# Softmax reciprocals in their own step, paired q and k tails, and probabilities scaled a head at a time

### What is the reference?

```python
emb = einsum('blk,ek->ble', patchify(x), W) + b         # 36 patches and a class token
h = concat([concat([cls, emb]) + pos_emb, txt], axis=1)  # (32, 165, 192)
q, k, v = split(layernorm(h) @ W_qkv + b_qkv, 3)         # each 8 x 192
attn = softmax(q @ k.T) / sqrt(192)                      # 8 heads, 165 x 165
h = h + (attn @ v) @ W_proj + b_proj
z = layernorm(h)
top_p, top_i = top_k(softmax(z @ gate_w.T), 2)
buf = scatter(z, expert and rank, where rank < capacity) # dropped beyond it
y = buf + (silu(g) * u) @ w2   where g, u = split(rms(2 * buf) * norm_w @ w13, 2)
out = h + sum over k of weight * y[expert and rank]
```

### What was edited?

The reciprocal of head s is one instruction for both halves of the tokens, in step s (heads 0 and 1 aside) and not in step s+1 behind the next max; ScalarE signals once per head, behind both exponentials. GpSimd scales both halves of a head in two instructions, not four, and signals once; TensorE waits for the whole head ahead of its four transposes. The statistics of the sequence after next go from step 4 to step 8, and parts of the expert choice move one step up. The last 64 of the 192 columns of q and k, for which each bank held one head's in either half of the partitions, are laid out so that two banks together give two neighbouring heads in each half: ScalarE and VectorE take them in two instructions for two banks, not four. The counting of the experts goes ahead of the first q product, and the seventh v product from step 10 to between q and k. The first scores of the next turn stand after 28, not 26, of the projection's passes.

```diff
# the ring's order
-                uses += [v[s - 4]] if s >= 4 and leads else []
-            uses += q[0:1] if leads else []
-            uses += routing[2:] if follows else []
-            uses += q[1:] + k + v[7:] if leads else []
-            return uses + y[1:]
+                uses += [v[s - 4]] if 4 <= s < 10 and leads else []
+            if not leads:
+                return uses + routing[2:] + y[1:]
+            return uses + (routing[2:] if follows else []) + q + v[6:7] + k + v[7:] + y[1:]
...
# GpSimd
             def normed(g, i):
 
+                pool.wait_ge(inv_ready, i * HEADS + (g + 1))
                 if g >= 2 or not (isinstance(i, int) and i == 0):
                     pool.wait_ge(probs_t_full, i * HEADS + (g - 1))
-                for t in range(2):
-                    pool.wait_ge(inv_ready, i * (2 * HEADS) + (2 * g + t + 1))
-                    inv = row_inv[:, g, t:t + 1]
-                    main, rest = probs[:, g % 3, t, 0:KEYS], probs[:, g % 3, t, KEYS:]
-                    thrice = probs_n[:, g % 2, t, KEYS:KEYS + 3 * REST].rearrange("p (n s) -> p n s", n=3)
-                    nc.gpsimd.tensor_tensor(probs_n[:, g % 2, t, 0:KEYS], main, inv.to_broadcast([T0, KEYS]), ALU.mult)
-                    nc.gpsimd.tensor_tensor(thrice, rest.unsqueeze(1).to_broadcast([T0, 3, REST]),
-                                            inv.unsqueeze(2).to_broadcast([T0, 3, REST]), ALU.mult).then_inc(probs_ready, 1)
+                inv = row_inv[:, g, :].unsqueeze(2)
+                rest = probs_n[:, g % 2, :, KEYS:KEYS + 3 * REST].rearrange("p t (n s) -> p t n s", n=3)
+                nc.gpsimd.tensor_tensor(probs_n[:, g % 2, :, 0:KEYS], probs[:, g % 3, :, 0:KEYS], inv.to_broadcast([T0, 2, KEYS]), ALU.mult)
+                nc.gpsimd.tensor_tensor(rest, probs[:, g % 3, :, KEYS:].unsqueeze(2).to_broadcast([T0, 2, 3, REST]),
+                                        inv.unsqueeze(3).to_broadcast([T0, 2, 3, REST]), ALU.mult).then_inc(probs_ready, 1)
...
# ScalarE
             def qk_high(i, part, kind, n):
...
+                last = nc.scalar.copy(by_token(main)[:, :, 2 * n:2 * n + 2], src[:, 0:S, :])
+                if n % 2:
+                    a.wait_ge(main_low, (0 if part == "before" else i * 4 + 4) + 2 * (kind == "k") + n // 2 + 1)
+                    ends = tail_banks(part, kind, n)
+                    for half in range(2):
+                        js = slice(2 * (n - 1) + 2 * half, 2 * (n - 1) + 2 * half + 2)
+                        last = nc.scalar.copy(by_token(pair)[0:64, :, js], ends[64 * half:64 * half + 64])
+                last.then_inc(ring_act, 1)
...
# VectorE
             def qk_low(i, part, kind, n):
...
+                last = nc.vector.tensor_tensor(by_token(lm)[:, :, js], src[:, 0:S, :], by_token(hm)[:, :, js].bitcast(F32), ALU.subtract)
+                if n % 2 == 0:
+                    last.then_inc(main_low, 1)
+                else:
+                    ends = tail_banks(part, kind, n)
+                    for half in range(2):
+                        js = slice(2 * (n - 1) + 2 * half, 2 * (n - 1) + 2 * half + 2)
+                        dst = by_token(q_l1)[0:64, :, js] if kind == "q" else by_token(pair)[64:128, :, js]
+                        last = nc.vector.tensor_tensor(dst, ends[64 * half:64 * half + 64], by_token(pair)[0:64, :, js].bitcast(F32), ALU.subtract)
+                    last.then_inc(ring_dve, 2)
...
             def invs(i, g):
-                for t in range(2):
-                    v.wait_ge(exp_done, i * (2 * HEADS) + (2 * g + t + 1))
-                    nc.vector.reciprocal(row_inv[:, g, t:t + 1], row_sum[:, g, t:t + 1]).then_inc(inv_ready, 1)
+                v.wait_ge(exp_done, i * HEADS + (g + 1))
+                nc.vector.reciprocal(row_inv[:, g, :], row_sum[:, g, :]).then_inc(inv_ready, 1)
...
                     if s < HEADS:
                         maxes(i, s)
-                    if s <= HEADS:
-                        invs(i, s - 1)
+                    if s == 2:
+                        invs(i, 1)
                     if s == 2 and leads:
                         xt_low(i, part)
                     if s < HEADS + 2:
                         probs_t_l(i, s - 2)
+                    if s < HEADS:
+                        invs(i, s)
...
-                    if s == 4 and two_follow:
+                    if s == 8 and two_follow:
                         ln1_stat(i + 2)
...
# TensorE
-                for t in range(2):
-                    pe.wait_ge(probs_ready, i * (2 * HEADS) + (2 * g + t + 1))
-                    for part in range(2):
+                pe.wait_ge(probs_ready, i * HEADS + (g + 1))
+                for part in range(2):
+                    for t in range(2):
...
-                if leads:
-                    qk(i, part, "q", 0)
                 if follows:
                     counting(part, i, i - 1)
...
-                for n in range(1, 4):
+                for n in range(4):
                     qk(i, part, "q", n)
+                v_product(i, part, 6)
                 for n in range(4):
                     qk(i, part, "k", n)
                 v_product(i, part, 7)
```

More of the change, by code:

```diff
@@ L79, in turn @@
                 uses += y[0:1] if s == 9 else []
-                uses += [v[s - 4]] if s >= 4 and leads else []
-            uses += q[0:1] if leads else []
-            uses += routing[2:] if follows else []
-            uses += q[1:] + k + v[7:] if leads else []
-            return uses + y[1:]
+                uses += [v[s - 4]] if 4 <= s < 10 and leads else []
+            if not leads:
+                return uses + routing[2:] + y[1:]
+            return uses + (routing[2:] if follows else []) + q + v[6:7] + k + v[7:] + y[1:]
         self.lists = {
-            "before": xt + v[:4] + q + k + v[4:],
+            "before": xt + v[:4] + q + v[4:5] + k + v[5:],
             "first": turn(False, True),
@@ L159, in sem @@
             return persistent.enter_context(nc.semaphore(name))
-        bank = [persistent.enter_context(nc.psum_tensor(f"bank{n}", [128, 512], F32)) for n in range(8)]
-        ring = bank[:GB]
+        ring_banks = persistent.enter_context(nc.psum_tensor("ring_banks", [128, GB, 512], F32))
+        ring = [ring_banks[:, n, :] for n in range(GB)]
+        bank = ring + [persistent.enter_context(nc.psum_tensor(f"bank{n}", [128, 512], F32)) for n in range(GB, 8)]
         score_bank = bank[5:7]
@@ L336, in build @@
         q_doubled = sem("q_doubled")
+        main_low = sem("main_low")
         o_doubled = [sem(f"o_doubled{t}") for t in range(2)]
@@ L415, in pieces @@
             both = lambda t: t.rearrange("p n (k d) -> p n k d", k=2)
-            return [(both(dst[:, :, 0:256]), src[:, :, :, 0:128]), (both(dst[:, :, 256:]), src[:, :, :, 128:D])]
+            four = lambda t: t.rearrange("p (g b) c -> p g b c", b=2)
+            tails_ = src.rearrange("p n k d -> p (n k) d").rearrange("p (g h b) d -> p g h b d", h=2, b=2)
+            return [(both(dst[:, :, 0:256]), src[:, :, :, 0:128])] + [
+                (four(dst)[:, :, b, 256:].rearrange("p g (h d) -> p g h d", h=2), tails_[:, :, :, b, 128:D]) for b in range(2)]
         def runs_of(g):
@@ L452, in ring_bank, with tail_banks @@
             return ring[(begin + uses.lists[part].index(name)) % GB]
+        def tail_banks(part, kind, n):
+            begin = {"before": 0, "first": uses.size("before")}.get(part, uses.size("before") + uses.size("first"))
+            first = (begin + uses.lists[part].index((kind, n - 1))) % GB
+            assert first + 1 < GB
+            return ring_banks[:, first:first + 2, 2 * SP:2 * SP + S].rearrange("p k s -> p s k")
         def carried(eng, row, carrier):
@@ L525, in _ @@
             sp.dma_start(bias_raw[0:paired, 0:256].rearrange("n (k d) -> n k d", k=2), pairs[:, :, 0:128]).then_inc(bias_loaded, 16)
-            sp.dma_start(bias_raw[0:paired, 256:].rearrange("n (k d) -> n k d", k=2), pairs[:, :, 128:D]).then_inc(bias_loaded, 16)
+            for b in range(2):
+                ends = b_qkv[0:2 * W].rearrange("(g h b d) -> g h b d", h=2, b=2, d=D)[:, :, b, 128:D]
+                sp.dma_start(bias_raw[b:paired:2, 256:].rearrange("n (h d) -> n h d", h=2), ends).then_inc(bias_loaded, 16)
             sp.dma_start(bias_raw[paired:, :], b_qkv[2 * W:3 * W].rearrange("(n c) -> n c", c=2 * D)).then_inc(bias_loaded, 16)
@@ L629, in turn @@
                 load_v(i + 1, 0)
-                store_v(part, i, 5, 6)
+                store_v(part, i, 5)
                 double_o(i, part, 1)
                 double_q(i, part)
-                store_v(part, i, 7)
+                store_v(part, i, 6, 7)
             sp.wait_ge(stage1_done, 4)
@@ L937, in _ @@
                 if r == 0:
-                    a.wait_ge(bias_loaded, 16 * 3)
+                    a.wait_ge(bias_loaded, 16 * 4)
                     nc.scalar.copy(bias_h[:], bias_raw[:]).then_inc(bias_high, 1)
@@ L957, in qk_high @@
```

(60 more changed lines are left out.)

### What did one profiled run look like?

One profiled execution on the slowest core, in us unless ns is written; L12 is line 12 of the kernel. 1 busy time (PEld: TensorE's weight loads), 2 busy tenths in 40 slices (PEclk: granted clock), 3 DMA queues, 4 the chain that ended last, 5 costly groups with the idle time before them and its releaser, 6 DMA issues.

```text
span 2285.7 us, 59387 instructions
## 1 busy us (share of the span) xinstructions
PE 2046.9 (90%) x17550; PEld 1925.1 (84%) x17550; DVE 1579.5 (69%) x5773; ACT 1193.0 (52%) x3994; POOL 1209.4 (53%) x2823
## 2 busy tenths in 40 slices
PE   3478999999999999999999999999999399999997
PEld 3368888898888889988888888898888399999997
DVE  3444777777777777777777777777777366766774
ACT  2343555555555555555555555555555145555553
POOL 0122556565665566565656565565665325555554
PEclk9687999999999999999999999999999699999999
DMA  9476444434444444444444444344444224444432
GB/s 197 84 211 183 114 114 118 127 103 110 112 129 110 113 114 129 110 109 110 116 124 108 109 121 129 104 110 111 118 119 124 45 50 74 73 78 80 79 57 26
DMA packets 306911, 248.89 MB, mean 109 GB/s; under 512 B 87010, under 2 KB 299585, under 8 KB 306801
## 3 DMA queue, kind: packets, MB, share of 16 engines
q1 hardware_dynamic: 249788, 217.03, 36.4%
q0 software_dynamic: 41984, 19.26, 6.3%
q10 hardware_dynamic: 15093, 12.03, 1.9%
HBM read 121.13 MB, written 108.18 MB: 100 GB/s over the span
## 4 chain that ended last, share of the span: by engine, by line
POOL 37%; issue 30%; PE 21%; DVE 5%; DMA 3%; POOLq 2%; ACT 2%; SPq 0%; DVEq 0%; ACTq 0%
PE bank L1607 19%; POOL slot_rows L783 8%; POOL probs_n L807 8%; POOL probs_n L806 5%; POOL tick L685 2%; POOL rs L727 2%; DMA bias_raw<-in_L_attn_b_qkv 1%; POOL x_norm L745 1%; POOL h_res L789 1%; POOL out_rows L888 1%; PE bank L1905 1%; POOL x_norm L746 1%; POOL rms L753 1%; POOLq L479 1%; DMA img<-in_x 1%
## 5 line engine op out<-in xcount | busy, mean ns | idle before, releaser
L806 POOL TENSOR_TENSOR probs_n<-probs,row_inv 83x128 f32<-83x128 f32 x512 | 203.4, 397 | 409.8 <-DVE row_inv L1336 408.6
L994 ACT ACTIVATE probs<-bank,neg_max 83x165 f32<-83x165 f32 x512 | 197.5, 390 | 209.1 <-DVE neg_max L1331 206.3
L1772 PE MATMUL bank<-ident,probs_n 83*128 83x83 f32 x1024 | 165.8, 261 | 104.5 <-POOL probs_n L807 65.5
L888 POOL DMA_INDIRECT out_rows<-y_out,token_i x128 | 206.3, 1612 | 87.0 <-issue 75.0
L1772 PEld LDWEIGHTS bank<-ident,probs_n 83*128 83x128 f32 x1024 | 105.3, 147 | 162.8 <-POOL probs_n L807 137.0
L783 POOL DMA_INDIRECT slot_rows<-z_row,slot_i x128 | 220.4, 1722 | 40.3 <-issue 37.3
L1607 PE MATMUL bank<-xt_h,wq_h 128*128 128x166 f32 x768 | 213.6, 278 | 1.9 <-DVE o_l L1352 1.9
L1607 PE MATMUL bank<-xt_l,wq_hb 128*128 128x166 f32 x768 | 213.6, 278 | 0.0
L1607 PE MATMUL bank<-xt_h,wq_l 128*128 128x166 f32 x768 | 213.5, 278 | 0.0
L1607 PE MATMUL bank<-xt_h,wq_hl 128*128 128x166 f32 x768 | 213.3, 278 | 0.0
L1607 PE MATMUL bank<-xt_l,wq_h 128*128 128x166 f32 x768 | 212.1, 276 | 0.0
(11 more groups left out here) (257 smaller groups left out, 8204.5 us busy)
## 6 DMA issues: line engine op xcount, KB each, us to landing
v_rows<-v_out SPq DMA_DIRECT2D x128, 288.0 KB, 2.6
v_rows<-v_out SPq DMA_DIRECT2D x128, 240.0 KB, 2.8
v_h<-v_rows SPq DMA_DIRECT2D x64, 384.0 KB
v_l<-v_rows SPq DMA_DIRECT2D x64, 384.0 KB
v_rest<-v_rows SPq DMA_DIRECT2D x192, 126.0 KB
q_h<-q_h SPq DMA_DIRECT2D x32, 330.0 KB, 3.5
slot_rows<-empty_row ACTq DMA_DIRECT2D x8, 1313.0 KB
zs_in<-slot_rows SPq DMA_DIRECT2D x32, 328.2 KB
```

Source lines behind the costliest of these rows:

```text
L806: nc.gpsimd.tensor_tensor(probs_n[:, g % 2, t, 0:KEYS], main, inv.to_broadcast([T0, KEYS]), ALU.mult)
L888: pool.indirect_dma_start(out=out, out_offset=bass.IndirectOffsetOnAxis(ap=token_i[:, c, t:t + 1], axis=0), in_=y_out[:, c % 2, t, :], in_ ...
L994: nc.scalar.activation(probs[:, g % 3, t, 0:S], src[:, t, 0:S], ACT.Exp, bias=neg_max[:, g, t:t + 1], accum_out=row_sum[:, g, t:t + 1]).th ...
L1772: last = nc.tensor.transpose(probs_t_bank[:, part * SP + t * T0:part * SP + (t + 1) * T0], probs_n[:, g % 2, t, part * KEYS:(part + 1) * K ...
```

### How long did it take before?

| | |
|---|---|
| median time | 2283.24 us |
| the profiled execution's own time | 2287.52 us |
| its span | 2285.7 us |
| mean granted TensorE clock (share of full) | 0.949 |
| TensorE matmuls busy | 2046.9 us (90%) |
| VectorE busy | 1579.5 us (69%) |
| ScalarE busy | 1193.0 us (52%) |
| GpSimd busy | 1209.4 us (53%) |
| TensorE idle before the transposes of the probabilities (line 1772) | 104.5 us, of it 65.5 for GpSimd's line 807 |
| GpSimd idle before the first scaling (line 806) | 409.8 us, of it 408.6 for the reciprocal (line 1336) |

### Did it help?

Run time went down by 1.1%.

The new kernel takes 2259.59 us (median of five runs, 2250.62 to 2265.57) against 2283.24 us (five runs, 2279.5 to 2286.7): ratio 0.989, 95% interval 0.9861 to 0.9918. It is 23.7 us faster. The trace of the new kernel is of its fastest execution (2250.62 us), that of the kernel before of one of 2287.52 us.

The account below looks back on a forecast made before the run. The prediction took the attention stage to be bound by TensorE, waiting in part for GpSimd's scaled probabilities. From 2283 us it took 44 for shorter waits and added 10 for whole-head waiting: 2249 us, range 2222 to 2274.

Parts of the forecast that it names:

- the gain: TensorE's waits for GpSimd's scaled probabilities in attention: two thirds were expected to go, 44 us.
- the price: TensorE's transposes in attention: it can no longer turn a head's first half early, 0.3 us in one head a turn, 10 us.
- the place of the reciprocal: VectorE's reciprocal behind the next head's max mostly holds GpSimd, which stood 3.44 us idle before head 4's.
- the pool: TensorE's waits for GpSimd's scaled probabilities, from which the change can win: 66 us in 32 turns, 65.5 by the page.
- GpSimd's doubled operation: GpSimd's scaling of both halves at once: an estimated 0.7 us, so two save almost nothing over four.
- Paired tails and early counts: Tails relieve VectorE by about 1 us per two banks, counts free GpSimd sooner; neither holds TensorE: zero.
- The forecast way to slower: VectorE waits for both exponentials before bank-freeing subtractions: 0.2 us in six steps of 32 turns, 2321 us; slower 0.10.

### Why was the prediction right, and where its steps failed?

It forecast 2249 us (2222 to 2274) and the kernel took 2259.59; the direction and the range held. That the sum came close is luck: both of its large terms were far too small, the gain by half and the price by a factor of six, and they offset each other.

**The main cause.** Two small edits on VectorE are worth 95 us, and two other parts of the change, the expert choice moved up and the scaling of whole heads, together take some 68 of them back. With only the reciprocals put into their own step and the statistics of the sequence after next moved from step 4 to step 8, the kernel before took 2191.89 us instead of 2286.65. With the whole change, but the expert choice one step later in the turn, it took 2197.75 us. The whole change took 2259.59. So the new kernel's gain of 24 us is what is left of 95 us after the expert choice, moved up into step 7, has met the head-wise scaling.

**What the reciprocal was held by.** The prediction said that GpSimd was mostly held by the place of the reciprocal, behind the next head's max. The reciprocals moved alone gave 26 us; the statistics moved alone gave 61 us. With the reciprocals alone GpSimd was early, but TensorE's wait passed to VectorE's low part (22.2 us in 500, before 4.9), since that stood behind the same long step 4, in which the statistics even wait for a load. The cause was VectorE's in-order queue, and the reciprocal one of two things late in it. The prediction had the statistics in its rows and priced them together with the reciprocals, but as the lesser of the two. Both together gave 95 us.

**The gain, forecast 44 us, was 95.** The forecast took the counted waits for GpSimd, 65.5 us, as the pool, and two thirds of them as the gain. Two thirds did go: with both edits they fell from 20.3 to 7.3 us in 500, while the waits for VectorE's low part rose from 4.9 to 11.4. But counted waits are not all that a late producer costs; the pool was mis-sized. The head-5 transposes started 2.6 us a turn sooner with both edits (15.09 for 17.68 us), the turn ended 3.2 us sooner (46.35 for 49.54), and 31 turns of that are 99 us. Of the 3.2 us only 1.0 was counted idle time of TensorE. Another 0.7 was "busy" time of the transposes, whose groups the waits had split (5.16 us a turn before, 4.42 with both), and 1.35 was the clock: behind the waits it fell, and in the 29 turns measured it stood at 0.50 for 78 us before and never with both edits, which is some 39 us of full-clock time. One such stretch of the kernel before, where transposes had waited 1.09 and 0.35 us:

```profile
738.90:741.20 2.30, 0.86 (x9) 0.53 (x7) 1.54 (x9) 1.68 (x11) 1.57 (x5) 1.00 0.12 41
741.20:743.10 1.90, 1.90 (x18) 1.73 (x18) 1.83 (x9) 1.23 (x6) 1.18 (x2) 0.99 0.01 3
743.10:746.20 3.10, 3.10 (x17) 2.84 (x16) 1.85 (x11) 1.39 (x8) 1.13 (x4) 0.50 0.33 93
```

TensorE is busy 0.86 of 2.30 us, works on at full clock, and then gets 0.50 for 3.1 us. The Trainium skill, "TensorE: Matmul & The Clock Gate", section "What's actually happening", says that the clock has two levels and is set by how busy the engine has been of late. The trace agrees: 1.00 or 0.50, the lower one behind a gap.

**The price, forecast 10 us, was 62 to 68.** The prediction saw the price in TensorE's waiting for whole heads. That price does not show: with everything else the same, head 5 is turned 0.28 us sooner when whole heads are scaled than by halves (14.78 for 15.06 us), and the new kernel with the choice later, still scaled head by head, takes 2197.75 us, 6 more than the 2191.89 of the two edits alone, with overlapping intervals (0.958 to 0.9656 and 0.9555 to 0.9631). That second pair is no clean test, since the choice stands a step later there than even in the kernel before; head-wise scaling with the choice in its old place was not run. The step that failed is another: the prediction put no price on the expert choice at all. Moved up one step, the choice stands for 1.5 us between the reciprocal of head 7 and the low part of head 6, 0.74 us of it new in that step, and TensorE's transposes of head 7 wait 1.69 us. On top of the two edits alone, the move cost 26 us (2191.89 to 2217.69). With head-wise scaling it costs 62 us (2197.75 to 2259.59, against the later choice), and scaling by halves again, with the choice left where it is, brings the new kernel to 2211.65 us.

**How the two work together.** In step 7 GpSimd scales head 7 while VectorE does the choice. In the new kernel two products of the choice took 0.38 and 0.33 us, where the same instructions take 0.17 when nothing is in the way. The first ended at 633.42 us and GpSimd's first scaling at 633.39; the second at 633.98 and GpSimd's second at 633.95. VectorE waited out both, 0.37 us in all, and so in the other turns (the first product takes 0.38 us in the mean). The Trainium skill, "SBUF — State Buffer", section "🔬 SBUF: two separate sides", says that a VectorE operation with two inputs in SBUF and a GpSimd operation that reads it exclude each other for a whole instruction; both of these are of that kind, and the trace agrees. With shorter scalings (0.40 us, when put back to halves) only one product was stretched, to 0.26. The wait of TensorE behind it was 1.69 us in the one case and 1.26 in the other. After the longer one the clock fell to 0.50 for 3.3 us in 15 of 30 turns, which makes the projection there up to 1.5 us longer; after the shorter one it stayed at 1.00. In the turn's starts the new kernel loses against scaling by halves 0.61 us by the transposes of head 7, 0.67 more in the projection, and 1.32 us at the end, of which 31 turns make 41 us.

The 0.61 us is not the choice's alone. GpSimd, done sooner with two scalings for a head, can start its residual addition beside VectorE's `square` in step 4, and in 13 of 29 turns this took 1.04 us or more for 0.35. VectorE's next steps then come 0.7 us later than in the other turns, and head 7 is turned some 0.95 us later than by halves; in the other turns it is 0.26 us later. From the lengths of the turns, of the 40 us between the two profiled executions (2250.62 and 2210.75) an estimated 21 are half clock in the projection, 9 the stretched `square` and 8 the choice beside the scaling. That the addition holds the `square` up is read from their times (it ended 0.22 us after the addition); no run tests it alone.

**GpSimd's doubled operation.** Estimated at 0.7 us, measured 0.61: two of them take 1.17 us for a head and not the 1.47 of four. The 0.3 us that it saves was forecast at almost nothing. It lets head 5 be turned 0.28 us sooner, and it lets the residual addition meet the `square`.

**Paired tails and early counts: zero, as forecast.** From the first q product to the second half of the projection TensorE takes 14.28 us before (14.61 less 0.33 for the counting inside) and 14.29 now (15.16 less 0.87 for the v product inside). VectorE's work on the tails fell from 245.7 to 142.0 us, 0.8 us per two banks where about 1 was forecast, and it holds nothing. The clearest pair is the new kernel scaled by halves, 2211.65 us, and the kernel before with the two edits and the choice moved up, 2217.69 us: they differ only in the paired tails, the early counts, the ring's order and the passes ahead of the first scores, and their intervals overlap (0.9655 to 0.9726 and 0.9669 to 0.9743). Each of these by itself was not run.

**The forecast way to slower** was that VectorE would stand waiting for both exponentials. It does, 0.40 us in each of steps 5 to 7, but it is not what the new kernel loses by: with the choice later the waits are the same 0.40 us and the kernel is 62 us faster, and with a reciprocal for each half the second one starts as late behind the max (1.41 us for 1.42). What the wait costs by itself no run shows.

**What stays open** is why half of the turns with the 1.7 us wait keep the full clock while the others lose it. The stretched `square` does not decide it: 6 of the 13 turns with it lost the clock, and 8 of the 16 without.

### What carries over to other kernels?

On an engine that works in program order, ask of each operation what stands behind it before the next thing that the bottleneck waits for: one line that moved 1.5 us of statistics out of a full step was worth 61 us, and small bookkeeping moved into another full step cost 26 to 62. Don't size a gain by the idle time before one row: stretches at half clock and a part of the waits inside groups of short matmuls are counted as busy, so measure a turn by the starts of its matmuls. Ask of an engine that comes free sooner what it starts next, and beside what: here two meetings of GpSimd and VectorE came of it. Test the parts of a bundled change apart and together: here a move that cost 26 us by itself cost 62 beside the scaling of whole heads.

### What did the runs show of the hardware?

- A gap on TensorE of 1.70 us was followed, 1.8 us later, by 3.3 us at 0.50 of the clock in half of the turns; with gaps of some 1.3 us at the same place in two other kernels the clock was 1.00 in every turn from 250 to 1600 us. The longest gap alone does not tell, though: in the kernel before the clock fell behind a stretch whose longest gap was 1.09 us, with 0.86 of 2.30 us busy. A wait can therefore cost about as much again behind it: up to 1.5 us in the projection for a 1.7 us wait.
- Two 83x16 products on VectorE, 0.17 us each, became 0.38 and 0.33 us beside GpSimd scalings of 0.61 us, and ended 0.03 us after them. The reductions between them kept their 0.17 us.
- An 83x192 sum of squares on VectorE, 0.35 us when GpSimd stood idle, took 1.04 us beside a GpSimd addition of 83x384 and ended 0.22 us after it.
